# A mixture-of-experts router: one-hot experts of layer 1 moved from VectorE and ScalarE to GpSimd, with the chain around them reordered

### What is the reference?

```python
logits = xf @ router_weight
probs = softmax(logits)
topw, topi = top_k(probs, TOPK)                     # TOPK = 8
topw = topw / topw.sum(axis=-1, keepdims=True)
...
pos = arange(m * TOPK) - starts[se]                 # place of a row in its expert's list
valid = pos < CAP                                   # CAP = 128
xe = zeros((E, CAP, d)).at[se, pos].set(xf[tok], mode='drop')
h = silu(einsum('ecd,edi->eci', xe, gate_proj)) * einsum('ecd,edi->eci', xe, up_proj)
ye = einsum('eci,eid->ecd', h, down_proj)
out = zeros((m, d)).at[tok].add(where(valid[:, None], ye[se, posc], 0.0) * flat_w[order][:, None])
```

### What does the change do?

Layer 1's one-hot of the expert is now made by GpSimd, one choice at a time, in eight operations that compare with the expert and multiply by the row's number within the pair; VectorE's compare and ScalarE's multiply go. The half without the number goes too: a new tile counts in how many pairs a slot of the list had already been filled, from which the pair's number is worked out at the end. The router's chain sits one unit earlier in a step of layer 1, the sums of the gathered rows have other units, and the one-hot of the place moves from unit 7 to unit 11. In the first steps of layer 1 the gathers are split around the root and the bf16 parts, and the fill has units of its own. In layer 0 five of the eight scatters of a pair are issued one step earlier, in the place stage.

```diff
-PACE = ((0, 2, 4, 6, 8, 10, 12, 14), (2, 3, 4, 5, 6, 8, 10, 11))
...
...
...
+FULL = 6
 PRODUCTS = (0, 1, 2, 3)
-ADDED = (4, 6, 9, 10)
+ADDED, TWO, ONE, ALL = (4, 5, 7, 8), 6, 9, 12
+def units_of_sum(s0):
+    if s0 >= FULL:
+        return PRODUCTS, ADDED, TWO, ONE, ALL
+    if s0 == FULL - 1:
+        return (8, 9, 10, 11), (10, 11, 13, 14), 12, 13, 15
+    if s0 == FULL - 2:
+        return (12, 13, 14, 15), (15, 15, 15, 15), 15, 15, 15
+    return (8, 9, 10, 11), (15, 15, 15, 15), 15, 15, 15
...
-        rankf = ab("rankf", [P, 2, K], BF16)
+        rankf = ab("rankf", [P, 2, K])
         posi = [ab(f"posi{b}", [P, K], I32) for b in range(NB)]
         hotr = ab("hotr", [P, K, P], BF16)
-        hote = ab("hote", [P, 2, K, E], BF16)
+        hote = ab("hote", [P, K, E], BF16)
...
                 def scatter(k, unit):
-                    if not st.on("post"):
+                    stage = "place" if k < AT_ONCE else "post"
+                    if not st.on(stage):
                         return
-                    b = st.buf("post")
+                    b = st.buf(stage)
...
-                    else:
-                        paced(unit)
-                    g.indirect_dma_start(xs_d[:, :], bass.IndirectOffsetOnAxis(posi[b][:, k:k + 1], 0),
+                    paced(unit)
+                    g.indirect_dma_start(xs_d[:, :], bass.IndirectOffsetOnAxis(row_all[:, row(st.pair(stage) * K + k, 1)], 0),
                                          xr[b][:, 0:T], None).then_inc(d_sent[b], 16)
...
-                    paced(unit)
+                    if st.on("attn"):
+                        paced(unit)
                     g.indirect_dma_start(yg[:, k, :], None, y0_d[:, :],
                                          bass.IndirectOffsetOnAxis(row_all[:, row(st.pair("load") * K + k, 1)], 0))\
                      .then_inc(d_yg[k // 4], 16)
+                def expert_row(k):
+                    if not st.on("post"):
+                        return
+                    if k == 0:
+                        pool.wait_ge(s_eq, st.n1("post"))
+                        wait(pool, s_lsp, st.n1("post", 1, 0))
+                    ins = g.tensor_scalar(hote[:, k, :], iota_r[:, 0:E], rankf[:, 1, k:k + 1], part1[:, 0:1],
+                                          ALU.is_equal, ALU.mult)
+                    if k == K - 1:
+                        ins.then_inc(s_hote, 1)
...
                 roots()
                 if L == 0:
-                    for k in (0, 1, 2, 3):
+                    for k in (5, 6, 7):
                         scatter(k, PACE[L][k])
+                    scatter(0, PACE[L][0])
                     rotated()
-                    for k in (4, 5):
+                    for k in (1, 2):
                         scatter(k, PACE[L][k])
                     remainder()
-                    scatter(6, PACE[L][6])
+                    scatter(3, PACE[L][3])
                     third_part()
-                    scatter(7, PACE[L][7])
-                elif st.on("attn"):
-                    for k in range(K):
-                        gather(k, PACE[L][k])
+                    scatter(4, PACE[L][4])
+                else:
+                    if 0 < st.s0 < FULL:
+                        for k in range(AHEAD_OF_ROOTS, K):
+                            gather(Step(1, st.s0 - 1), k, 0)
+                    if st.s0 >= FULL - 1:
+                        for k in range(K):
+                            gather(st, k, PACE[L][k])
+                            expert_row(k)
                     remainder()
                     third_part()
-                else:
-                    remainder()
-                    third_part()
-                    for k in range(K):
-                        gather(k, PACE[L][k])
+                    if st.s0 < FULL - 1:
+                        for k in range(AHEAD_OF_ROOTS):
+                            gather(st, k, 0)
...
-                    if L == 1 and u == 11 and st.on("post"):
-                        act.wait_ge(s_eq, st.n1("post"))
-                        a.mul(hote[:, 1, :, :], hote[:, 0, :, :], part1[:, 0:1]).then_inc(s_hote, 1)
...
-                    if u == (10, 12)[L] and st.on("route"):
+                    if u == (10, 11)[L] and st.on("route"):
...
-                    if u == (6, 9)[L] and st.on("route"):
+                    if u == (6, 8)[L] and st.on("route"):
...
-                    if u == 11 - L and st.on("front"):
+                    if u == (15 if filled else (11, 9)[L]) and st.on("front"):
...
+                def statistics():
+                    dve.wait_ge(s_x2, st.n1("front"))
+                    ch.add(v_.bn_stats(stats[:, 0, :], x2[st.buf("front")][:, :]), "stats0")
+                def moments():
+                    wait(dve, s_xn, last(st, "front"))
+                    ch.join("stats0")
+                    v_.bn_aggr(mv[:, 0, :], stats[:, 0, :]).then_inc(s_mvx, 1)
+                if L == 1 and st.s0 < FULL and st.on("front"):
+                    statistics()
+                    moments()
...
-                    if u == 10 and st.on("place") and L == 1:
+                    if u == 13 and st.on("place") and L == 1:
+                        wait(dve, s_lhs, st.n1("place", 1, 0))
                         ch.join("rank")
-                        ch.add(v_.tensor_copy(rankf[:, :, :], rank[:, :, :]), "rankf")
-                    if u == 1 and st.on("post") and L == 1:
-                        ch.join("rankf")
-                        wait(dve, s_hote, st.n1("post", 1, 0))
-                        wait(dve, s_lsp, st.n1("post", 1, 0))
-                        v_.tensor_tensor(hote[:, 0, :, :], over_k(iota_r[:, 0:E]), over_e(rankf[:, 1, :]), ALU.is_equal)\
-                          .then_inc(s_eq, 1)
-                    if u == 8 and st.on("place") and L == 0:
+                        wait(dve, s_hote, st.n1("place", 1, 0))
+                        v_.tensor_copy(rankf[:, :, :], rank[:, :, :]).then_inc(s_eq, 1)
+                    if u == 5 and st.on("place") and L == 0:
...
-                        hold(dve, d_sent[b], st.nbuf1("place", 16 * K) - 16 * K)
-                        v_.tensor_scalar(posi[b][:, :], chosen[b][:, :], -CHOSEN, None, ALU.add).then_inc(s_posi, 1)
-                        v_.tensor_scalar(row_all[:, row(st.pair("place"), K)], chosen[b][:, :], -CHOSEN, None, ALU.add)
-                    if L == 1 and u in ADDED and st.on("comb"):
...
+                        v_.tensor_scalar(row_all[:, row(st.pair("place"), K)], chosen[b][:, :], -CHOSEN, None, ALU.add)\
+                          .then_inc(s_posi, 1)
+                    added, two, one, all_ = units_of_sum(st.s0)[1:]
...
-                    if L == 1 and u == 13 and st.on("comb"):
...
-                        v_.tensor_tensor(x2[b][:, :], ys[:, 0, :], ys[:, 4, :], ALU.add).then_inc(s_x2, 1)
...
+                        if u == all_:
...
+                            v_.tensor_tensor(x2[b][:, :], ys[:, 0, :], ys[:, 4, :], ALU.add).then_inc(s_x2, 1)
...
-                    if u == 7 and st.on("post") and L == 1:
+                    if u == 11 and st.on("post") and L == 1:
+                        dve.wait_ge(s_eq, st.n1("post"))
                         v_.tensor_tensor(hotr[:, :, :], over_k(iota_r), over_e(rankf[:, 0, :], P), ALU.is_equal)\
                           .then_inc(s_lhs, 1)
...
-                        ch.add(v_.scalar_tensor_tensor(id_acc[:, :], ps[:, 0:E], float(P * st.pair("post")), id_acc[:, :],
-                                                       ALU.mult, ALU.add), "ids")
-                        ch.join("ids")
-                        v_.tensor_tensor(id_acc[:, :], ps[:, E:2 * E], id_acc[:, :], ALU.add).then_inc(s_list, 1)
-                    if u == 13 - 2 * L and st.on("back"):
+                        if st.pair("post"):
+                            ch.join("given")
+                        v_.tensor_tensor(id_acc[:, :], ps[:, 0:E], id_acc[:, :], ALU.add).then_inc(s_list, 1)
+                        dve.wait_ge(s_list, st.n1("post"))
+                        ch.add(v_.scalar_tensor_tensor(given[:, :], id_acc[:, :], 0.0, given[:, :], ALU.is_gt, ALU.add),
+                               "given")
+                    if u == 13 - 3 * L and st.on("back"):
...
+                def q_rows(st):
+                    b = st.buf("front")
+                    product("Q", "front", [(s_xn, st.n("front"))],
+                            [(wbd[L][n][:, :], xn[b][:, :]) for n in ("qr", "q")[L]], s_qp)
...
+                    if u == 15 and st.on("front") and L == 1 and st.s0 == FULL - 2:
+                        q_rows(st)
...
                         for k in range(K):
-                            ins = m_.matmul(ps[:, 0:2 * E], hotr[:, k, :], hote[:, :, k, :],
+                            ins = m_.matmul(ps[:, 0:E], hotr[:, k, :], hote[:, k, :],
                                             start=(k == 0), stop=(k == K - 1))
```

(116 more changed lines are left out.)

1 line of the change is left out of this document (removed).

### What does the profiler show before the change?

The page is one execution under the profiler, slowest core; times in us unless marked ns, Lnnn a source line. Parts: engine busy times, 40 slices in busy tenths (PEclk is TensorE's granted clock), DMA queues, the critical chain, the costliest instruction groups (busy, mean ns, idle before and its releaser), DMA issues. The chain is left out here.

```text
span 2099.5 us, 45251 instructions
## 1 busy us (share of the span) xinstructions
PE 1692.4 (81%) x12879; PEld 1127.5 (54%) x12879; DVE 1464.7 (70%) x4556; ACT 1264.3 (60%) x3268; POOL 986.2 (47%) x1114
## 2 busy tenths in 40 slices
PE   3999999999964999999995388888888888855551
PEld 2555555555533788998884144444444444444431
DVE  5888899999853445555434489999999999843331
ACT  1777777777742566666664277777777777721110
POOL 4257677777772000000003666565656563148783
PEclk9999999999986999999998599999999999969996
DMA  5678887777726966666664677887777775268856
GB/s 139 161 206 236 222 211 212 212 212 213 207 99 199 347 200 197 201 202 198 198 190 152 151 194 198 208 218 184 184 188 182 190 186 147 59 172 189 181 94 112
DMA packets 413088, 390.98 MB, mean 186 GB/s; under 512 B 46640, under 2 KB 385072, under 8 KB 412848
## 3 DMA queue, kind: packets, MB, share of 16 engines
q1 hardware_dynamic: 341888, 259.97, 46.5%
q0 software_dynamic: 37904, 90.22, 17.3%
q10 hardware_dynamic: 33056, 37.90, 6.2%
HBM read 233.74 MB, written 170.16 MB: 192 GB/s over the span
## 5 line engine op out<-in xcount | busy, mean ns | idle before, releaser
L851 ACT ACTIVATE prob<-psE 128x512 f32<-128x512 f32 x1024 | 601.4, 595 | 218.8 <-PE psE L1427 207.2
L1042 DVE TENSOR_REDUCE mx<-psS 128x2 f32<-128x512 f32 x1024 | 681.4, 673 | 60.3 <-PE psS L1416 53.9
L710 POOL DMA_INDIRECT yg<-y_d,row_all x256 | 270.0, 1055 | 605.0 <-SPq L373 485.1
L1427 PE MATMUL psE<-q,k 128*128 128x256 bf16 x2048 | 393.5, 274 | 24.8 <-ACT prob L851 22.1
L1416 PE MATMUL psS<-k,q 128*128 128x512 bf16 x1024 | 396.2, 389 | 18.6 <-DMA k<-k_stack_d 9.7
L1368 DVE TENSOR_TENSOR hid<-sil,psE 128x96 f32<-128x96 f32 x384 | 97.6, 254 | 333.3 <-ACT sil L948 333.2
L1532 PE MATMUL psE<-wt,xgT 128*128 (+1 forms) x1536 | 323.9, 334 | 1.2 <-ACT xgT L943 0.9
L698 POOL DMA_INDIRECT xs_d<-xr,posi x256 | 251.3, 982 | 95.8 <-ACT prob L851 53.0
L1427 PEld LDWEIGHTS psE<-q,k 128*128 128x128 bf16 x2048 | 185.2, 98 | 200.9 <-ACT prob L851 77.0
L1443 PE MATMUL psO<-prob,v 128*32 128x256 f32 x4096 | 275.0, 386 | 7.1 <-ACT osb L832 7.1
L943 ACT COPY xgT<-psS 128x256 f32<-128x256 f32 x384 | 144.6, 376 | 207.3 <-PE psS L1526 185.1
(11 more groups left out here) (217 smaller groups left out, 2681.1 us busy)
## 6 DMA issues: line engine op xcount, KB each, us to landing
xg<-xs_d SPq DMA_DIRECT2D x320, 128.0 KB, 2.6
y_d<-y_all SPq DMA_DIRECT2D x320, 128.0 KB, 2.3
q<-q_stack_d SPq DMA_DIRECT2D x128, 256.0 KB
k<-k_stack_d SPq DMA_DIRECT2D x128, 256.0 KB
wt<-in_gu ACTq DMA_DIRECT2D x128, 192.0 KB, 3.8
q_stack_d<-parts SPq DMA_DIRECT2D x64, 192.0 KB
k_stack_d<-parts SPq DMA_DIRECT2D x64, 192.0 KB
wt<-in_dn ACTq DMA_DIRECT2D x128, 96.0 KB, 4.4
```

Source lines behind the costliest of these rows:

```text
L710: g.indirect_dma_start(yg[:, k, :], None, y0_d[:, :], bass.IndirectOffsetOnAxis(row_all[:, row(st.pair("load") * K + k, 1)], 0))\
L851: a.activation(prob[gr][:, u % 4, :], psE[ring][:, :], ACT.Exp, scale=SCALE).then_inc(s_exp, 1)
L1042: v_.tensor_reduce(mx[b][:, bg // 4, :].rearrange("p (h r) -> p h r", h=2)[:, :, (bg % 4) * 2 + tt], psS[(UNITS * (st.s0 - LAG["smax"]) + ...
L1427: ins = m_.matmul(psE[ring][:, i * T:(i + 1) * T], k2[b][:, bg, hh * T + i * P:hh * T + (i + 1) * P], q2[b][:, bg, :], start=True, stop=True)
```

### What were the times without the change?

| what | value |
|---|---|
| median of 3 runs | 2104.34 us (2101.3 to 2106.86) |
| profiled execution | 2101.2 us, span 2099.5 us |
| PE busy | 1692.4 us (81%) |
| VectorE (DVE) busy | 1464.7 us (70%) |
| ScalarE (ACT) busy | 1264.3 us (60%) |
| GpSimd (POOL) busy | 986.2 us (47%) |
| attention of layer 0 ends | about 650 us |
| experts of layer 0 end | about 1131 us |
| scatters of layer 0 behind its last exponentials, 618 to 648 us | one every 1.26 us, bare of any wait |
| first maxima of layer 1 | 1177 us |
| VectorE busy in 1500 to 1550 us, layer 1's attention | 49.11 of 50 us |
| PE, ScalarE and GpSimd there | 41.30, 39.35 and 29.71 us |
| a remainder on GpSimd, 128 x 512 | 1161 ns |

### What was expected?

VectorE was taken to set the pace in layer 1's steady stretch, 20.3 us a step. Gains of 18, 13, 10 and 5 us sum to 46 us, of which 38 were kept: 2066 us, range 2042 to 2094.

### What happened to the run time?

New time over old: 1.040, so slower.

The change takes 2187.87 us (2184.69 to 2191.56, 8 runs) against 2103.16 us before: a ratio of 1.040, 95% interval 1.0389 to 1.0411. It is 84.7 us slower.

A forecast was written before the change was run, and what follows sets the result against it.

The forecast's parts named there:

- GpSimd's eight new small operations are off that path: Layer 1's steady stretch: VectorE sets the pace, so GpSimd's added one-hot operations were counted at no cost.
- The rival: Layer 1: GpSimd's step fills up, its remainder reaches ScalarE late, each step grows 1.5 us: 2130 us; slower 0.09.
- First term: Layer 1's VectorE: the experts' one-hot compare leaves, 0.68 us a step over 27 steps, 18 us.
- Second term: Layer 1's VectorE: last addition, held up by GpSimd's remainder, moves ahead; half of 0.97 us kept, moved row compare feared: 13 us.
- Third term: Layer 1's fill: gathers put into GpSimd's idle gaps, about 10 us; layer 0's tail: five fewer scatters at its end, 5 us.

### Why was the prediction wrong?

It forecast 2066 us and the kernel took 2188.

- **The step that failed: "GpSimd's eight new small operations are off that path".** They carry nearly all of the loss. They lie between the gathers in GpSimd's program order, behind the root, which waits for VectorE's moments. Two engines wait for the last of them: TensorE for the list product, and VectorE for a cast that overwrites the numbers they read. So a step of layer 1 became a circle: moments, root, gathers and one-hot operations, VectorE's cast, and VectorE's work up to the next moments. In one step GpSimd's row took 18.5 us, and VectorE needed another 5.3 us from its cast to the end of the moments, with 0.17 us of waiting: 24.0 us with the hand-over, against 20.2 us before, when VectorE's own work set the pace. Over the 23 steps that hold both gathers and lists that is 88 us by this estimate; the exponentials of layer 1 took 89.6 us longer. With the eight operations taken back and everything else of the change left, the kernel took 2112 us instead of 2188; the kernel before with the operations and what they need, and nothing moved, took 2201 us. GpSimd could look free, since it was busy only 59% of that stretch before (29.71 of 50 us). Its gathers had 4.1 us of idle time a step in front of them, and of the 6.4 us that the operations took (0.80 us each) this gave way by 2.3 us. Another 2.9 us a step lay in front of the root, where these operations were not put; with four of them moved there, the kernel took 2130 us.
- **The rival named the right engine, the wrong wait and too small a size.** The strongest way to the other side was that GpSimd's step fills up and the remainder comes late to ScalarE, at 1.5 us a step and 2130 us. The step grew by 3.8 us. The remainder did come late, by 5.6 us a step instead of 1.2. But the trace shows the circle closing through VectorE's cast, not through ScalarE. With only four of the eight operations (choices 5 to 8 left out of the lists), ScalarE still stood 2.7 us a step for the remainder, VectorE's cast didn't wait for the operations, and the step was 21.6 us, against 21.3 us with none of them. What no run took apart is VectorE's wait from TensorE's for the same last operation; a second copy of the numbers, which would spare the cast its wait, was not tried. An operation's price had not been set: 64 elements take 0.59 us at the shortest and 0.80 us on average, and eight make nearly a third of the old step.
- **First term, 18 us for the compare that leaves VectorE.** The compare of 0.68 us did go, but VectorE no longer limited. Nor did its busy time a step fall to match, 19.62 us against 19.74; its cast alone took 0.87 us more.
- **Second term, 13 us for operations that hold each other up.** The mechanism was right: the last addition fell from 1.39 to 0.41 us when the remainder came later. What took its place was not the row compare that the prediction feared but the cast of the expert's number. It took 1.02 us for 16 elements, where the same cast took 0.16 us in most steps with VectorE comparing again: it is released by the last one-hot operation, just as the remainder starts. Without GpSimd's operations the trap closed twice, on the one-hot of the place (1.65 us, behind the remainder) and on the addition (1.37 us, behind the third part), and with both moved clear the kernel went from 2112 to 2057 us. So the term was too small for what could be had, and the units chosen had next to nothing of it. The Trainium skill, "SBUF — State Buffer", section "Who interferes with whom", says that a VectorE instruction with two inputs in SBUF contends with a GpSimd instruction that reads SBUF, that a cast may too, and that the later of the two blocks until the first is done. The durations after the change agree: the cast that began 0.17 us after the remainder ended 0.04 us after it. The kernel before agrees less well: the record of its addition begins 0.05 us ahead of the remainder's, and it was the addition that was held.
- **Third term, 15 us for the fill and layer 0's tail.** It was 9.0 us: the fill gave 6.6 us where 10 were forecast, for the gap of 3.15 us in front of a remainder was filled but the one of 5.01 us grew to 6.15; and 2.4 us had been won when layer 0's experts ended, where the tail was to give 5.

Main cause: eight GpSimd operations in front of VectorE's cast and TensorE's list product, in the circle that sets layer 1's step: +3.8 us in 23 steps.

### What carries over to other kernels?

An engine that is idle 40% of a stretch is not free: before work goes to it, follow the circle of waits through it and see whether the new operations stand between what releases it and what others wait for. That includes whoever reads their result and whoever overwrites their input. The idle time counts only where it lies. Of several engines that stand at the same place, the one that matters is the one that then works without a pause up to the next release. Ask for the price of the very operation (form, element type, number of elements) and not of one like it. Where VectorE and GpSimd both run element-wise work from SBUF, look at which pairs start together, since two operations moved by a few units were worth 55 us here.

### What did the runs show of the hardware?

A GpSimd tensor-scalar with two steps (compare, multiply) on bf16 took 0.59 us for 64 elements a partition and 2.09 us for 512, the shortest of each in 1300 to 1700 us, while VectorE's compare of 512, one step with two inputs, took 0.66 us. The Trainium skill, "GPSIMD Engine Reference", section 4.1 "Engine selection", calls one-input element-wise work on GpSimd roughly line-rate; this form is about three times slower than VectorE's compare, and the measurement decides. A VectorE cast of 16 elements took 1.02 us when it began just behind the start of a GpSimd operation of 1.15 us, and 0.16 us in most steps of the kernel without GpSimd's one-hot operations: here the delay went by the other engine's operation, not by the size of one's own.
